# The second attention layer's fc2 as one bf16 matmul over stacked three-part splits, and the b2 halves stacked likewise

## What was changed

Before, fc2 is one f32 matmul of `inner` (16 rows of values, one row of ones) against `fc2`. After, the 128 contraction rows are eight groups of 16. The host fills six of them with copies of fc1 and fc2, and the bias takes three rows of a seventh. Of each tile's `inner` VectorE puts the bf16 high, middle or low part into each group in four dependent operations. The parts of fc2 are made once, in `split_fc2`, in seven VectorE operations at the end of step 0. fc2 is then one bf16 matmul. It is issued inside the attention product, behind its first quarter, instead of ahead of the transposes of the normalised x1. For b2, both halves lie in one 128-row operand, so that each expert adds them in one matmul instead of two.

```diff
@@ TensorE, a step
-                if back2:
-                    pe.wait_ge(inner_done, i - 1)
+                def fc2_step():
+                    pe.wait_ge(inner_split, 4 * (i - 1))
                     pe.wait_ge(pre_done, min(i, TILES) if straight else i)
-                    pe.matmul(of_ps[:, :], inner[:], fc2[:], start=True, stop=True).then_inc(fc2_done, 1)
+                    if straight and i == 2:
+                        pe.wait_ge(fc2_split, 8)
+                    pe.matmul(of_ps[:, :], inner_parts[:], fc2_parts[:], start=True, stop=True).then_inc(fc2_done, 1)
                     rest(2)
+                if back2 and not cur:
+                    fc2_step()
...
                                            ctx_nat[p][j][:, c], start=(c == 0), stop=(c == C - 1))
+                        if back2 and c == 0:
+                            fc2_step()
@@ TensorE, an expert
-                            pe.matmul(y_ps[:, :], sel, b2_split[:, 0], start=True, stop=False)
-                            pe.matmul(y_ps[:, :], sel, b2_split[:, 1], start=False, stop=False)
+                            pe.matmul(y_ps[:, :], sel, b2_split, start=True, stop=False)
@@ VectorE
+            def split_inner(t):
+                at = 4 * t
+                dve.wait_ge(inner_done, t + 1)
+                after(dve, fc2_done, t)
+                dve.tensor_copy(inner_parts[:], inner[:]).then_inc(inner_split, 1)
+                alone(dve, inner_split, at + 1)
+                dve.tensor_tensor(masked[64:P, :], inner[64:P, :], inner_parts[64:P, :], ALU.subtract
+                                  ).then_inc(inner_split, 1)
+                alone(dve, inner_split, at + 2)
+                dve.tensor_copy(inner_parts[64:P, :], masked[64:P, :]).then_inc(inner_split, 1)
+                alone(dve, inner_split, at + 3)
+                dve.tensor_tensor(inner_parts[96:P, :], masked[96:P, :], inner_parts[96:P, :], ALU.subtract
+                                  ).then_inc(inner_split, 1)
+            def split_fc2():
+                rest = x1[:, 0]
+                mid, low = (x1[:, 1, n * (D // 2):(n + 1) * (D // 2)].bitcast(BF16) for n in range(2))
...
+                dve.tensor_copy(fc2_parts[:], fc2[:]).then_inc(fc2_split, 1)
+                dve.tensor_tensor(rest, fc2[:], fc2_parts[:], ALU.subtract).then_inc(fc2_split, 1)
+                dve.tensor_copy(mid, rest).then_inc(fc2_split, 1)
+                dve.tensor_tensor(low, rest, mid, ALU.subtract).then_inc(fc2_split, 1)
+                dve.tensor_scalar(fc2_parts[:], fc2_parts[:], is_high, None, ALU.mult).then_inc(fc2_split, 1)
+                dve.scalar_tensor_tensor(out=fc2_parts[:], in0=mid, scalar=is_mid, in1=fc2_parts[:], op0=ALU.mult,
+                                         op1=ALU.add).then_inc(fc2_split, 1)
+                dve.scalar_tensor_tensor(out=fc2_parts[:], in0=low, scalar=is_low, in1=fc2_parts[:], op0=ALU.mult,
+                                         op1=ALU.add).then_inc(fc2_split, 2)
@@ VectorE, a step
                     dve.reciprocal(rden, den).then_inc(rden_done, 1)
+                if back2:
+                    split_inner(i - 2)
                 if back2:
                     dve.wait_ge(fc2_done, i - 1)
@@ VectorE, the end of step 0
+                    split_fc2()
                     proj_low(2)
```

More of the change, by code:

```diff
@@ L52, with program @@
 RESTS = ((9, 2, 0, 0, 5, 6, 0), (4, 2, 18, 11, 5, 38, 7))
+GROUP_PART = np.array([0, 1, 2, -1, 0, 1, 0, -1])
 PB, H1 = 0, 128
 RT, PX = 0, 16
-def program(nc, x, ctx, ctx_tr, w_nat, w_t, wq_t, wk_t, b_row, b_col, fc1_w, fc1_b, fc2_t, fc2_b, wg, bg,
+def program(nc, x, ctx, ctx_tr, w_nat, w_t, wq_t, wk_t, b_row, b_col, fc1_w, fc1_b, fc2_rows, wg, bg,
             w1, b1, w2, b2, consts, consts16, out):
@@ L124, in program @@
         x3_t = sb("x3_transposed", [P, 2, C, P], F16)
-        cst = sb("tables_f32", [P, 2 * P + E + 1], F32)
+        cst = sb("tables_f32", [P, 2 * P + E + 5], F32)
         ident, mask = cst[:, 0:P], cst[:, P:2 * P]
-        desc, p_index = cst[:, 2 * P:2 * P + E], cst[:, 2 * P + E:2 * P + E + 1]
+        desc = cst[:, 2 * P:2 * P + E]
+        p_index, p_fold, is_high, is_mid, is_low = (cst[:, 2 * P + E + n:2 * P + E + n + 1] for n in range(5))
         cst16 = sb("tables_bf16", [P, 2 * D + 2 * P], BF16)
@@ L136, in program @@
         fc1_bias = sb("fc1_bias", [P, 1], F32)
-        fc2 = sb("fc2", [P, D], F32)
+        fc2 = sb("fc2_raw", [P, D], F32)
+        fc2_parts = sb("fc2_parts", [P, D], BF16)
+        inner_parts = sb("inner_parts", [P, P], BF16)
         wg_raw = sb("wg_raw", [P, C, E], F32)
@@ L175, in program @@
         b2_raw = carve(D)
-        b2_split = carve(D).bitcast(F16).rearrange("p (s n) -> p s n", s=2)
+        b2_split = carve(D // 2).bitcast(F16)
         b1_e = [carve(H // P) for _ in range(2)]
@@ L208, in program @@
         small_lo = sem("small_lo")
-        zeroed = sem("zeroed")
+        fc2_split = sem("fc2_split_steps")
         padded = sem("padded")
@@ L258, in program @@
         inner_done = sem("inner_done")
+        inner_split = sem("inner_split_steps")
         fc2_done = sem("fc2_done")
@@ L417, in load_smalls @@
                 sp.dma_start(cst16[:], consts16).then_inc(smalls_in, 16)
[L419 to L423, removed]
+                sp.dma_start(fc1_rows[:], fc1_w.partition_broadcast(P)).then_inc(padded, 16)
+                sp.dma_start(fc1_bias[:], fc1_b).then_inc(padded, 16)
+                sp.dma_start(fc2[:], fc2_rows).then_inc(padded, 16)
             def step(i, k, p, ahead2, ahead, cur, back1, back2):
@@ L491, in _ @@
             sp.wait_ge(b2_zero, 1)
-            sp.dma_start(b2_raw[0:E, :], b2).then_inc(b2_in, 16)
+            for at in (0, 32):
+                sp.dma_start(b2_raw[at:at + E, :], b2).then_inc(b2_in, 16)
             sp.wait_ge(att_done, TILES)
@@ L596, in step @@
                     if straight and i == 2:
-                        pe.wait_ge(padded, 16 * 4)
+                        pe.wait_ge(padded, 16 * 3)
                     pe.matmul(small_ps[:, H1:H1 + P], fc1_rows[:], exp_t[:], start=True, stop=True).then_inc(h1_done, 1)
@@ L766, in step @@
                     act.wait_ge(h1_done, i - 1)
-                    after(act, fc2_done, i - 2)
-                    if straight and i == 2:
-                        act.wait_ge(zeroed, 4)
+                    after(act, inner_split, 4 * (i - 2))
                     act.activation(inner[:], small_ps[:, H1:H1 + P], ACT.Relu, bias=fc1_bias[:]).then_inc(inner_done, 1)
@@ L866, in _ @@
             rows_hi(0)
-            act.wait_ge(b2_in, 16)
-            act.activation(b2_split[:, 0], b2_raw, ACT.Copy, scale=WS).then_inc(b2_hi, 1)
+            act.wait_ge(b2_in, 16 * 2)
+            act.activation(b2_split, b2_raw, ACT.Copy, scale=WS).then_inc(b2_hi, 1)
             each_expert(act, expert)
@@ L892, in _ @@
             norm_stats(0, 0, x_ahead[:], mv[:, 0])
-            dve.memset(fc1_rows[:], 0.0).then_inc(zeroed, 1)
-            dve.memset(fc1_bias[:], 0.0).then_inc(zeroed, 1)
-            dve.memset(fc2[:], 0.0).then_inc(zeroed, 1)
             dve.memset(carry[:], 0.0).then_inc(carry_done, 1)
-            dve.wait_ge(zeroed, 2)
-            dve.memset(fc1_bias[32:33, :], 1.0).then_inc(zeroed, 1)
             dve.wait_ge(consts_in, 16)
@@ L905, in proj_low @@
                                          op0=ALU.mult, op1=ALU.subtract).then_inc(proj_lo, 1)
+            def split_inner(t):
[14 more added lines that the diff above has]
+                mid, low = (x1[:, 1, n * (D // 2):(n + 1) * (D // 2)].bitcast(BF16) for n in range(2))
+                dve.wait_ge(padded, 16 * 3)
+                dve.tensor_copy(fc2_parts[:], fc2[:]).then_inc(fc2_split, 1)
+                dve.wait_ge(fc2_split, 1)
+                dve.tensor_tensor(rest, fc2[:], fc2_parts[:], ALU.subtract).then_inc(fc2_split, 1)
+                dve.wait_ge(fc2_split, 2)
+                dve.tensor_copy(mid, rest).then_inc(fc2_split, 1)
+                dve.wait_ge(fc2_split, 3)
+                dve.tensor_tensor(low, rest, mid, ALU.subtract).then_inc(fc2_split, 1)
+                dve.tensor_scalar(fc2_parts[:], fc2_parts[:], is_high, None, ALU.mult).then_inc(fc2_split, 1)
+                dve.wait_ge(fc2_split, 5)
+                dve.scalar_tensor_tensor(out=fc2_parts[:], in0=mid, scalar=is_mid, in1=fc2_parts[:], op0=ALU.mult,
+                                         op1=ALU.add).then_inc(fc2_split, 1)
+                dve.wait_ge(fc2_split, 6)
+                dve.scalar_tensor_tensor(out=fc2_parts[:], in0=low, scalar=is_low, in1=fc2_parts[:], op0=ALU.mult,
+                                         op1=ALU.add).then_inc(fc2_split, 2)
             def place(t, q):
@@ L1103, in rows_lo @@
                 dve.wait_ge(e_idx, e + 1)
-                dve.tensor_scalar(is_e, p_index, e_index[:, 0:1], None, ALU.is_equal).then_inc(e_sel_steps, 1)
```

(22 more changed lines are left out.)

## The computation

```python
# x: 32 x 64 x 512 = 2048 tokens of 512; INNER = 16, E = 16, H = 2048
x = x + xattn(layernorm(x), ctx_1024, W, b)

# self-attention layer: q, k in bf16 with rope, causal; hidden_states = layernorm(x)
o = sum_k(exp(q @ k.T / sqrt(512)))          # one number per token
o = relu(o @ fc1_w.T + fc1_b)                # 16 numbers per token
x = x + o @ fc2_w.T + fc2_b                  # 512 per token

# experts: each token goes to one expert, 128 slots per expert
h = relu(buf @ W1[e] + b1[e])
y = h @ W2[e] + b2[e]
x = x + gate * y[slot]
```

## Baseline

| | before |
|---|---|
| time, median of 3 runs | 825.16 us (823.88 to 825.38) |
| the profiled execution: time | 825.31 us |
| the profiled execution: span of the trace | 823.6 us |
| TensorE matmul busy | 788.4 us (96%) |
| VectorE busy | 539.9 us (66%) |
| ScalarE busy | 396.0 us (48%) |
| GpSimd busy | 142.6 us (17%) |
| mean granted TensorE clock | 0.993 |
| chain that ended last | PE 76%, POOL 7%, DVE 6%, issue 5% |
| of it fc2 (line 607) | 2% |

### Profiler output for the unedited kernel

One profiled execution on the slowest core, in us unless ns is written; L12 is line 12 of the kernel. 1 busy time (PEld: TensorE's weight loads), 2 busy tenths in 40 slices (PEclk: granted clock), 3 DMA queues, 4 the chain that ended last, 5 costly groups with the idle time before them and its releaser, 6 DMA issues.

```text
span 823.6 us, 20494 instructions
## 1 busy us (share of the span) xinstructions
PE 788.4 (96%) x7831; PEld 519.6 (63%) x7831; DVE 539.9 (66%) x1161; ACT 396.0 (48%) x647; POOL 142.6 (17%) x380
## 2 busy tenths in 40 slices
PE   5899999999999999999889999999999999999995
PEld 3456666666665666565437767667777766677763
DVE  2265666665566656656776777757788777777880
ACT  2343333333333333334426666656666766766670
POOL 2211123333222223311220000001101010011110
PEclk9999999999999999999999999999999999999999
DMA  9999665566555655555259999949999999999930
GB/s 349 386 352 378 251 252 212 203 235 247 217 211 193 242 218 191 228 216 235 72 193 337 375 384 384 366 169 365 349 379 374 369 389 360 389 350 366 388 131 13
DMA packets 46661, 232.99 MB, mean 283 GB/s; under 512 B 9030, under 2 KB 9158, under 8 KB 22035
## 3 DMA queue, kind: packets, MB, share of 16 engines
q1 hardware_dynamic: 42770, 223.36, 72.0%
q0 software_dynamic: 3840, 8.93, 2.8%
HBM read 219.12 MB, written 16.84 MB: 286 GB/s over the span
## 4 chain that ended last, share of the span: by engine, by line
PE 76%; POOL 7%; DVE 6%; issue 5%; ACT 2%; DMA 2%; POOLq 1%; DVEq 0%; SPq 0%; ACTq 0%
PE out_fc_ps L710 13%; PE scores_ps L539 7%; PE out_fc_ps L509 5%; PE out_fc_ps L511 5%; PE out_fc_ps L510 5%; PE q_routing_ps L509 4%; PE q_routing_ps L511 4%; PE q_routing_ps L510 4%; PE k_self_scores_ps L511 4%; PE k_self_scores_ps L510 4%; PE k_self_scores_ps L509 4%; PE u_att_ps L622 3%; PE out_fc_ps L607 2%; PE transposes_a_ps L518 2%; PE u_att_ps L509 2%
## 5 line engine op out<-in xcount | busy, mean ns | idle before, releaser
L880 DVE SCALAR_TENSOR_TENSOR ions_then_split_chunks<-raw_weights,ions_then_split_chunks 128x2048 f16<-128x2048 f32 x64 | 145.4, 2285 | 57.7 <-ACT ions_then_split_chunks L837 57.3
L837 ACT ACTIVATE ions_then_split_chunks<-raw_weights 128x2048 f16<-128x2048 f32 x64 | 120.3, 1934 | 0.0
L509 PE MATMUL q_routing_ps<-ctions_then_expert_tiles,ions_then_split_chunks 128*128 128x128 f16 x512 | 87.8, 220 | 0.0
L510 PE MATMUL q_routing_ps<-ctions_then_expert_tiles,ions_then_split_chunks 128*128 128x128 f16 x512 | 87.7, 219 | 0.0
L511 PE MATMUL q_routing_ps<-ctions_then_expert_tiles,ions_then_split_chunks 128*128 128x128 f16 x512 | 87.7, 219 | 0.0
L880 DVE SCALAR_TENSOR_TENSOR text_then_split_chunks<-ntext_then_raw_weights,text_then_split_chunks 128x2048 f16<-128x2048 f32 x32 | 72.8, 2288 | 7.1 <-ACT text_then_split_chunks L837 7.1
L1191 POOL DMA_INDIRECT out<-ctions_then_expert_tiles x16 | 27.9, 1746 | 280.4 <-DVE ctions_then_expert_tiles L1123 165.6
L856 ACT ACTIVATE ctions_then_expert_tiles<-q_routing_ps,ctions_then_expert_tiles 128x128 f32<-128x128 f32 x128 | 37.4, 398 | 76.2 <-PE q_routing_ps L511 76.2
L856 ACT ACTIVATE ctions_then_expert_tiles<-k_self_scores_ps,ctions_then_expert_tiles 128x128 f32<-128x128 f32 x128 | 36.9, 382 | 56.2 <-PE k_self_scores_ps L511 56.2
L837 ACT ACTIVATE text_then_split_chunks<-ntext_then_raw_weights 128x2048 f16<-128x2048 f32 x32 | 61.3, 1935 | 0.0
L710 PE MATMUL out_fc_ps<-ntext_then_raw_weights,ctions_then_expert_tiles 128*128 128x512 f32 x128 | 56.3, 592 | 0.0
(11 more groups left out here) (208 smaller groups left out, 2174.3 us busy)
## 6 DMA issues: line engine op xcount, KB each, us to landing
raw_weights<-w SPq DMA_DIRECT2D x64, 1024.0 KB, 7.1
ntext_then_raw_weights<-w SPq DMA_DIRECT2D x48, 1024.0 KB, 7.0
ntext_then_raw_weights<-ctx_tr SPq DMA_DIRECT2D x16, 1024.0 KB, 6.7
ntext_then_raw_weights<-ctx SPq DMA_DIRECT2D x16, 1024.0 KB, 6.8
text_then_split_chunks<-ctx_tr SPq DMA_DIRECT2D x16, 1024.0 KB, 6.7
text_then_split_chunks<-ctx SPq DMA_DIRECT2D x16, 1024.0 KB, 6.8
text_then_split_chunks<-w SPq DMA_DIRECT2D x16, 1024.0 KB, 10.0
slot_table<-rows_for_slots SPq DMA_DIRECT2D x16, 258.0 KB, 10.8
```

Source lines behind the costliest of these rows:

```text
L509: pe.matmul(out_ps, left[0], right[0], start=first, stop=False)
L510: pe.matmul(out_ps, left[0], right[1], start=False, stop=False)
L837: act.activation(w_split[kk][:, 0], raw[kk], ACT.Copy, scale=WS).then_inc(w_hi[kk], 1)
L880: dve.scalar_tensor_tensor(out=dst, in0=src, scalar=scale, in1=high, op0=ALU.mult, op1=ALU.subtract).then_inc(done, 1)
```

## Expected

It took attention steps to be bound by the loop through GpSimd, ScalarE and TensorE, level with TensorE's work. Loop +10.8, start +2.5, later steps -1.8 and 0.3 lost twice, experts -3.5: together +8.6, so 833 us, range 817 to 838.

## Timing with the edit

The kernel now needs 1.8% more time.

The changed kernel takes 839.62 us (median of 4 runs, 837.71 to 840.1) against 825.13 us before: the ratio is 1.0177, 95% interval 1.0159 to 1.0196. It is 14.5 us slower. The profiled execution has a span of 838.4 us, 14.8 us more than before, and a mean granted clock of 0.985 instead of 0.993.

What follows compares the result with a forecast made beforehand.

Steps and rivals of the forecast that it cites:

- The loop bounds the steady steps, and the later add lengthens them by 0.9 us each: Attention steps: the add behind fc2 starts 0.9 us later, lengthening some 12 steps that close GpSimd's loop, +10.8 us.
- The way to a faster kernel that was weighed: GpSimd's loop has slack in most steps or VectorE's splits hide: about 810 us; chance of faster 0.22.
- One matmul less for b2 per expert: Experts: one matmul less in each of 16 experts, 0.22 us each, saves 3.5 us.
- The two steps behind the loop give back 0.9 us each and the last two lose 0.3 us each: End of attention steps: two steps give back about 0.9 us of TensorE each, -1.8 us; last two lose 0.3 us each.
- The seven operations that split fc2 delay the start: End of step 0: seven VectorE operations of up to 0.7 us each delay the first steps by about 2.5 us.

## Looking back

### Why the prediction was wrong

The change set out to save TensorE about 0.9 us per tile and 0.2 us per expert. The kernel got 14.5 us slower (839.62 us against 825.13). The main cause is the loop of the attention steps through GpSimd: the add behind fc2 feeds two chains of 1/std on GpSimd, ScalarE normalises with their results, and TensorE needs those rows before it can finish the step. The change makes fc2 shorter (0.34 us instead of 1.14) but lets the add behind it start later, 3.39 us behind the start of fc1 instead of 2.26, and a step grows from 23.39 to 24.43 us. With three operations cut from each of GpSimd's chains, the changed kernel took 824.09 us and a step 22.97 us, against 23.03 us for the kernel before with the same cut: without that loop in force the change costs nothing in these steps. It does not gain there what fc2 got shorter either; TensorE's wait for the normalised x1, 3.7 us over ten steps, takes back nearly half of that, and no run separates the rest. The whole cost of the change fell from 14.5 to 5.9 us by that cut; what is left lies at the start and in the last steps.

- *The loop bounds the steady steps, and the later add lengthens them by 0.9 us each: +10.8 us.* Right in cause; that the size agrees so well is in part luck. Twelve steps were counted, but the first two of them got shorter, by 0.5 us together, and the other ten cost 10.3 us, 1.03 us each: 9.8 us in all. The four VectorE operations were put at 1.3 to 1.6 us and take 1.46 us (270.09 to 271.55 us); the first quarter of the attention product ends within 0.3 us of them. Both hold fc2: with one operation in place of four a step still took 24.39 us, with the four operations kept and fc2 back in its old place mostly 24.3 to 24.6 us at the full clock, and only with both undone 23.11 us. The way to a faster kernel that was weighed, slack in GpSimd's loop, did not hold: with GpSimd's chains cut the kernel before took 23.03 us a step instead of 23.39, so it had none.
- *One matmul less for b2 per expert: -3.5 us.* Right: an expert takes 23.42 us instead of 23.64, and the lead of 18.3 us that the kernel before had at the last tile shrank to 14.8 us at the end.
- *The two steps behind the loop give back 0.9 us each and the last two lose 0.3 us each: -1.2 us in all.* This is the step that failed, in its sign: the last three steps, as measured from add to add, lost 1.57, 1.03 and 1.23 us, 3.8 us in all. It took for granted that TensorE bounds those steps, so that its saved time comes back. In fact, in the last two tiles fc2 waits for VectorE's parts of `inner`, and the four operations stand in that chain; in the step ahead of them TensorE ran in part at half its clock.

The timeline of the last tile in the kernel before, and of the last two in the changed one, VectorE and TensorE, shows it:

```profile
409.08 2.28 DVE L880 SCALAR_TENSOR_TENSOR ions_then_split_chunks<-raw_weights,ions_then_split_chunks 128x2048 f16<-128x2048 f32 x1
410.50 1.13 PE L607 MATMUL out_fc_ps<-fc,inner 128*128 128x512 f32 x2
411.67 0.69 DVE L1000 TENSOR_TENSOR rows_for_slots<-out_fc_ps,x 128x512 f32<-128x512 f32 x1 [0.31 <-PE out_fc_ps L607]
```

```profile
411.41 0.61 PE L615 MATMUL out_fc_ps<-fc_parts,inner_parts 128*128 128x512 bf16 x1 [2.53 <-DVE inner_parts L924]
...
426.12 2.28 DVE L890 SCALAR_TENSOR_TENSOR ions_then_split_chunks<-raw_weights,ions_then_split_chunks 128x2048 f16<-128x2048 f32 x1
428.32 0.22 DVE L917 CAST inner_parts<-inner 128x128 bf16<-128x128 f32 x1
428.57 0.29 DVE L919 TENSOR_TENSOR masked_scores<-inner,inner_parts 64x128 f32<-64x128 f32 x1
428.90 0.22 DVE L922 CAST inner_parts<-masked_scores 64x128 bf16<-64x128 f32 x1
429.15 0.29 DVE L924 TENSOR_TENSOR inner_parts<-masked_scores,inner_parts 32x128 bf16<-32x128 f32 x1
...
429.50 0.39 PE L615 MATMUL out_fc_ps<-fc_parts,inner_parts 128*128 128x512 bf16 x1 [1.98 <-DVE inner_parts L924]
429.93 0.69 DVE L1042 TENSOR_TENSOR rows_for_slots<-out_fc_ps,x 128x512 f32<-128x512 f32 x1 [0.48 <-PE out_fc_ps L615]
```

TensorE waits 2.53 and 1.98 us for the parts. In the last tile they stand behind a 2.28 us split of expert weights on VectorE, a piece of work beside which fc2 itself could run before (fc2 at 410.50 us, that split from 409.08 to 411.36). From the end of that split to the add it was 0.31 us before and is 1.53 us now; these 1.22 us are all that the last step lost. With three of the four operations left out, the last three steps took 2.35 us less.

Part of the loss is the clock. The windows of TensorE's attention product of tile 15, first of the kernel before, then of the changed one (us, busy time of PE, PEld, DVE, ACT and POOL, PEclk, DMA share, GB/s):

```profile
376.00:378.00 2.00, 2.00 (x11) 0.91 (x12) 1.74 (x6) 0.72 (x2) 0.00 (x0) 1.00 0.99 418
```

```profile
390.00:392.00 2.00, 2.00 (x5) 0.24 (x5) 0.33 (x2) 0.60 (x1) 0.00 (x0) 0.51 0.99 410
392.00:394.00 2.00, 2.00 (x7) 0.67 (x8) 1.54 (x4) 0.00 (x0) 0.00 (x0) 0.64 1.03 434
```

Before, the clock stayed at its full level there; after, TensorE waits 0.69 us for the normalised x1 ahead of that product and goes on at 0.51, which is the 1.2 GHz level. The product with the fc2 inside it took 5.65 us. With three of the four operations left out the same wait of 0.69 us stood there, the clock stayed at 1.00, and product and fc2 took 4.06 us. So the half clock cost some 1.6 us in this stretch, and why it came in one kernel and not in the other is not shown. It is not the operations alone either: with those three left out and fc2 back in its old place as well, the last three steps still took 59.06 us against 56.41 in the kernel before, with a mean clock of 0.81 in the last of them.

- *The seven operations that split fc2 delay the start by about 2.5 us.* The mechanism was right, the size too small: the add of the first tile came 4.6 us later. VectorE passed on 3.1 us (the first x1 starts at 48.30 us instead of 45.23). From there to fc1 of that tile it took 28.36 us instead of 27.74, 0.6 us more, at a lower clock (0.66 instead of 0.83 on the mean of 50 to 60 us). The last 0.9 us is the later add behind fc1 in this tile itself (3.02 us instead of 2.09). With six of the seven left out, the add came 4.3 us sooner than in the changed kernel, but at a clock of 1.00, better than before the change.

By the terms, forecast against measured: loop +10.8 and +9.8, start +2.5 and +4.6, last steps -1.2 and +3.8, experts -3.5 and -3.5. The last steps are 5.0 of the 6.2 us between the sum, +8.6 us, and the measured +14.8 us of span; the start is most of the rest.

The Trainium skill, page "VectorE: DVE Perf Modes", section "The TRN2 errata — SBUF-src ops pay a fixed extra latency per instruction", says that a VectorE operation on SBUF pays a fixed cost per instruction, and that an f32 `tensor_tensor` add of N elements takes (N + 151) / 0.96 ns. An estimate by that formula for 128 elements is 0.29 us; this case's trace agrees, with 0.29 us for both subtractions, on 64 rows and on 32. The four small dependent operations together took 1.46 us here, more than the 0.80 us by which fc2 got shorter.

The Trainium skill, page "FP8 and Floating Point Precision", section "TensorE Precision Notes", says that a true f32 matmul takes four passes through the array. The traces agree: the f32 fc2 took 0.86 to 1.14 us in the chain, a 16-bit matmul of its width 0.22 us, and the new fc2 0.34 us. The saving on TensorE was real, but in the steady steps GpSimd's loop ended the step, and not TensorE's own work.

### What to carry to other kernels

Follow a value past the matmul that makes it: a shorter matmul helps only if its result comes sooner, and here its inputs came later by more than the matmul got shorter. When an engine that is busy 96% of the span has just waited 0.2 us for a chain through other engines, cost the change against that chain as well. The first and the last steps of a pipeline have bounds of their own, and there work that hides in the middle (four small operations, a one-time split) has to be costed on the engine that really ends the step.

### What the runs showed of the hardware that was not expected

- A wait of about 2 us can cost more than its length. With the bf16 fc2 put back ahead of the transposes, TensorE idled 1.7 to 2.0 us ahead of it in each of the ten middle steps; seven went on at the full clock (23.8 to 24.6 us), and three fell to 0.93 or 0.94 on the mean and took 25.5 to 25.9 us.
- TensorE's idle time as recorded for its matmuls said less than the loop cost: it waited 1.1 us for GpSimd's rows over the ten middle steps of the kernel before, while leaving out three operations in each of GpSimd's chains made each of these steps 0.36 us shorter.
- The same four dependent VectorE operations that split `inner` take 1.46 us in the rolled loop (270.09 to 271.55), with idle gaps of 0.15 us between them, and 1.12 us in the unrolled last step (428.32 to 429.44), with gaps of 0.03 to 0.04 us.
